# Moving the token operands V, the table loads and one variance within each half of a fused token-mixing kernel

## The chip, the cores and the metric

One core of a Trainium2 chip (trn2) runs the whole program in one launch. The metric is device time in microseconds, median of several runs. Five engines take part: TensorE (PE, with its weight loads PEld), VectorE (DVE), ScalarE (ACT), GpSimd (POOL) and SyncE (SP, which here only issues transfers).

## The reference

Three layers on 32 sequences of 256 positions and 256 channels, each of the last two followed by a layer norm:

```python
# token layer (S4-like): a kernel made of powers of dA
V = exp(log_dA[:, :, None] * arange(L))          # h, n, l
h = 2.0 * real(einsum('chn,hnl->chl', C * B, V))
# attention layer (RWKV): norm, W_tm, a recurrence over time, norm, W_cm, relu^2, W_cp
h = layernorm(h + attn(h))
# ffn: silu gate, two 1024 x 1024 layers with gelu, projection
g = silu(tlin(h, w1, s1)) * tlin(h, w2, s2)
g = gelu(tlin(g, h1, sh1)); g = gelu(tlin(g, h2, sh2))
out = layernorm(h + tlin(g, w3, s3))
```

## The kernel before

Time is cut into 32 chunks of 8 positions (256 columns: 32 sequences by 8 positions). Four stages run as a pipeline, with different chunks in flight:

- **a**: the token layer of a chunk, the first norm, the products k, v, r (a_kvr) and the recurrence (the wkv functions). The token products (a_tok, parts t = 0 and 1, lines 1853 to 1864) multiply V, the powers of the modes, with Zb, the weighted input.
- **b**: the channel mixing (b_cm, b_relu, b_cp), and a third norm (mean3, sum3, var3).
- **c**: the ffn on two chunks at once (512 columns): the gate layer c_w with c_gate, the layers c_k and c_h, the projection c_y. Values are split into a high and a low part; GpSimd makes the low parts (c_low, line 740) of what VectorE (c_gate) or ScalarE (c_gelu) wrote.
- **d**: the last norm (d_sum, d_mean, d_center, d_sq, d_sum_sq, d_var, d_rstd, d_out).

A unit is one pass of c over two chunks. It has two halves, j = 0 (c_w and most of c_k) and j = 1 (the rest of c_k, c_h, c_y). Each half also carries one chunk of a, one of b and one of d. `straight` (line 370) runs 17 units and a closing step. In every engine's block a function `stages(u, j)` writes its order for a half out by hand; the engines meet through semaphores: `after(eng, line, name, n)` waits for step `name` of chunk n. What stands behind a waiting instruction on its engine waits too.

Around the change:

- VectorE makes V of the next chunk, a + 1, in `g_v` (line 1432): for each part t a product (va, 1441), a second product into the scratch tile Vt (vc, 1445), and their sum (vs, 1447). `stages` calls g_v(a + 1, 0) behind wkv_bb (line 1782) and g_v(a + 1, 1) at the end of the half (line 1801). va of part 0 waits for the tables (ld_a) and for the token products of chunk a.
- Vt is also sq4 (line 295), into which ScalarE squares the last norm's values (d_sq, line 1085). So vc of part 0 waits for d_sum_sq, and d_sq for vs1.
- The tables for V and for GpSimd's g_modes (pq and cin, one buffer) are loaded by `load_a` (line 485): eight transfers on SyncE, which wait for zs1 and vc1 of the chunk before. `stages` of SyncE (line 572) calls it first in every half, before the weights wcs (load_m, load_q) and the ring of ffn weights (stream).
- TensorE's `stages` (line 2062): in j = 0 the order is w(0), means, w(1), d_mean, w(2, 3), variances of b and a, w(4, 5), d_var, w(6, 7), then k; at the end mean3, k(6), var3 and tok(). In j = 1 it is k(7, 0), the three means, k(7, 1), h(0, 0), the three variances (line 2095), h(1, 0) and so on.
- ScalarE's `stages` (line 1094): d_rstd (line 1141) stands ahead of b_rstd3 (line 1143). The Ln and Exp of a norm leave an approximate rstd that VectorE refines (newton).
- The gates: c_gate(m) (line 1619) multiplies two PSUM banks into gt, and casts them to G; w(m + 2) waits for gate m's product, k(0, 0) for all eight casts.

Of the kernel before, what the change touches and what calls it, by code (L numbers as in the profile page):

```python
# [20 lines left out]
ALU = mybir.AluOpType  # L21
# [70 lines left out]
def build(nc, c_in, log_dt, a_re, a_im, b_ri, par, w_tm, w_cs, w1, w2, h1, h2, w3, out, tpq, wlo):  # L92
    ctx = ExitStack()
    with ctx:
# [354 lines left out]
        def _(eng):  # L449
# [122 lines left out]
            def stages(u, j, lows=False):  # L572
                a, b, d = of_half(u, j)
                if a is not None and more(a):
                    load_a(a + 1)
                if b is not None:
# [12 lines left out]
                if j == 1:  # L589
                    stream(u, lows, "h3")  # L590
                if b is not None:
                    load_m(b, 3)
                    load_q(b, 2)
# [46 lines left out]
            eng.wait_ge(tab_pool, 3)  # L640
            put_pass(4)
            for r in range(RING):
                eng.wait_ge(put_h[r], 16 * ((NPIECE - 2) // RING))
# [266 lines left out]
        def _(eng):  # L910
# [174 lines left out]
            def d_sq(n, p):  # L1085
                after(eng, d_vec, "xc", n)
                after(eng, g_vec, "vs1", min(beside(n), CH - 1))
                eng.activation(sq4, hres[:, slot(n)], ACT.Square).then_inc(*d_act.step("sq"))
# [5 lines left out]
            def stages(u, j):  # L1094
# [43 lines left out]
                if j == 1 and a is not None:  # L1138
                    a_rstd(a, ap)
                if d is not None:  # L1140
                    d_rstd(d, dp)
                if prev is not None:
                    b_rstd3(prev, prev % 2)
                if j == 0 and a is not None:
# [93 lines left out]
        def _(eng):  # L1238
# [192 lines left out]

            def g_v(n, t):

                v = outer(V[:, t])
                vt = outer(Vt[:].rearrange("p c (x l) -> p (c x) l", l=P))
                if t == 0:
                    eng.wait_ge(ld_a, 128 * (n + 1))
                    after(eng, a_pe, "tok1", n - 1)
                elif isinstance(n, int) and n == 0:
                    after(eng, o_pe, "tok", 0)  # L1440
                eng.tensor_tensor(v, powers_of(t, 0), steps_of(t, 42), ALU.mult).then_inc(*g_vec.step(f"va{t}"))  # L1441
                if t == 0 and d_beside(n - 1) is not None:
                    after(eng, d_pool, "sum_sq", d_beside(n - 1))
                after(eng, g_vec, f"va{t}", n)
                eng.tensor_tensor(vt, powers_of(t, 16), steps_of(t, 32), ALU.mult).then_inc(*g_vec.step(f"vc{t}"))
                after(eng, g_vec, f"vc{t}", n)
                eng.tensor_tensor(V[:, t], V[:, t], Vt[:].rearrange("p c (x l) -> p (c x) l", l=P),  # L1447
                                  ALU.add).then_inc(*g_vec.step(f"vs{t}"))

# [34 lines left out]

            def flat(w):
                return w.rearrange("p l t -> p (l t)")

            def wkv_max(n, p):
# [17 lines left out]
            def wkv_bb(n, p):  # L1506
                after(eng, a_act, "lns", n)
                eng.tensor_tensor(t3[:], t3[:], mw[:], ALU.add).then_inc(*a_vec.step("bb"))

                after(eng, a_vec, "bb", n)  # L1510
                for h in range(CT):
                    eng.scalar_tensor_tensor(cur(half(e1[:, 1], h)), prv(half(t3[:], h)), col("w", h), cur(half(kw[:], h)),  # L1512
                                             ALU.add, ALU.subtract).then_inc(*a_vec.step(f"dl{h}"))
                after(eng, a_vec, "dl1", n)
                eng.tensor_scalar(cur(e2[:, 0]), cur(e1[:, 1]), 0.0, None, ALU.max).then_inc(*a_vec.step("mn"))
                eng.tensor_scalar(cur(e1[:, 0]), cur(e1[:, 1]), 0.0, None, ALU.min).then_inc(*a_vec.step("mx"))
# [210 lines left out]
            def stages(u, j):  # L1727
# [11 lines left out]
                def relu(i):  # L1739
                    if B:  # L1740
                        b_relu(b, i)

                if u and j == 0:
                    c_res(u - 1)
                if B:
                    b_center(b, bp)
# [3 lines left out]
                if D:  # L1750
                    d_center(d, dp)
                gates(2, 3, 4, 5, 6, 7)
                if A and j == 0:
# [3 lines left out]
                if D:  # L1757
                    d_out(d, dp)
                if A and j == 1:
                    a_norm(a, ap)  # L1760
# [18 lines left out]
                if A:  # L1779
                    wkv_bb(a, ap)  # L1780
                    if more(a):
                        g_v(a + 1, 0)
                relu(3)
# [13 lines left out]
                if a == CH - 1:  # L1797
                    after(eng, x_vec, "x1s", CH - 1)
                    eng.tensor_copy(x1w[:, 1, :, NT], x1_first[:]).then_inc(*o_vec.step("fix"))
                if A and more(a):  # L1800
                    g_v(a + 1, 1)
                if B and j == 1:
# [8 lines left out]
        def _(eng):  # L1811
# [250 lines left out]
            def stages(u, j, lows=False):  # L2062
# [32 lines left out]
                def variances():  # L2095
                    if B:
                        b_var(b, bp)
                    if A:
                        a_var(a, ap)
                    if D:  # L2100
                        d_var(d, dp)

# [26 lines left out]
                if j == 0:  # L2129
# [11 lines left out]
                    if A:  # L2141
                        a_var(a, ap)
                    w(4, 5)
                    if D:
                        d_var(d, dp)
                    w(6, 7)
                    k(0, 0)
# [22 lines left out]
                else:  # L2170
# [4 lines left out]
                    variances()  # L2175
                    h(1, 0)
                    h(0, 1)
                    h(1, 1)
# [141 lines left out]
```

## Time and profile before

| | |
|---|---|
| median of 3 runs | 2358.1 us (2357.86 to 2358.82) |
| the profiled execution's own time | 2351.85 us |
| its span, first to last instruction | 2350.1 us |
| busy TensorE / VectorE / ScalarE / GpSimd | 2196.7 / 1805.4 / 1190.8 / 1081.3 us |
| mean granted TensorE clock | 0.974 of full speed |
| chain of waits by engine | PE 65%, DVE 16%, POOL 8%, issue 6%, ACT 4% |

The busy times are of the profiled execution. An engine's idle time is put down to what released it: "[1.98 <-DVE V L1447]" behind an instruction says that its engine stood idle for 1.98 us before it, until line 1447 on VectorE had written V. The granted clock is 1.00 at 2.4 GHz and 0.50 at 1.2 GHz.

### The profile page before, as it was taken

What the parts mean: (1) busy time and instruction counts of PE and PEld (TensorE: products, weight loads), DVE (VectorE), ACT (ScalarE), POOL (GpSimd) and SP (SyncE); (2) the same over time, 40 slices, a digit from 0 to 9 for tenths busy, and PEclk for the clock granted to TensorE, in tenths of its full rate; (3) what the DMA queues carried; (4) which work ended last, traced back from release to release, by engine and by line L of the source; (5) the groups of instructions that cost most, each with busy time, mean ns of one, the idle gap of its engine ahead of it and who ended that gap; (6) DMA issues with size and microseconds to landing.
All of it is one profiled execution on the core that took longest, in us unless ns stands there. A gap on an engine that the chain in (4) does not pass through costs nothing.

```text
span 2350.1 us, 29848 instructions
## 1 busy us (share of the span) xinstructions
PE 2196.7 (93%) x9988; PEld 1818.5 (77%) x9988; DVE 1805.4 (77%) x2860; ACT 1190.8 (51%) x1979; POOL 1081.3 (46%) x1067
## 2 busy tenths in 40 slices
PE   7678899999999999999999999999999999999997
PEld 3467778878787887878788887878878787887877
DVE  7677888887787888778788777878877787887512
ACT  5644445555555445555444555544555554445434
POOL 3843444445444444545444444534544453443433
PEclk8789999999999999999999999999999999999999
DMA  9734434444444434434443443344344434433434
GB/s 313 219 113 129 130 112 116 121 121 124 122 118 120 123 113 121 125 112 120 120 121 113 120 130 115 112 120 120 112 121 125 119 113 120 121 112 112 130 112 139
DMA packets 479852, 298.42 MB, mean 127 GB/s; under 512 B 71120, under 2 KB 472656, under 8 KB 479696
## 3 DMA queue, kind: packets, MB, share of 16 engines
q1 hardware_dynamic: 474992, 284.59, 41.4%
q10 hardware_dynamic: 4704, 11.87, 1.4%
q8 instruction: 84, 1.38, 0.2%
q14 instruction: 72, 0.59, 0.1%
HBM read 273.07 MB, written 23.07 MB: 126 GB/s over the span
## 4 chain that ended last, share of the span: by engine, by line
PE 65%; DVE 16%; POOL 8%; issue 6%; ACT 4%; DMA 0%; SPq 0%; ACTq 0%; POOLq 0%; DVEq 0%
PE wide L1813 42%; PE bank L1813 23%; POOL H L746 4%; DVE e L1496 2%; DVE kk L1582 2%; DVE mw L1493 1%; DVE kk L1585 1%; ACT L913 1%; DVE sw L1504 1%; DVE V L1441 1%; DVE V L1447 1%; POOL hs L733 1%; DVE e L1512 1%; DVE gt L1627 1%; ACT e L1023 1%
## 5 line engine op out<-in xcount | busy, mean ns | idle before, releaser
L746 POOL TENSOR_TENSOR G<-gt,G 128x512 fp32r<-128x512 f32 (+1 forms) x272 | 363.2, 1339 | 459.1 <-ACT gt L1082 385.8
L1813 PE MATMUL wide<-G,ring 128*128 128x512 f32 (+1 forms) x2176 | 541.4, 399 | 6.9 <-DVE G L1631 6.6
L1813 PE MATMUL wide<-H,ring 128*128 128x512 f32 (+1 forms) x2176 | 516.0, 389 | 1.8 <-ACT H L1079 1.8
L1813 PEld LDWEIGHTS wide<-G,ring 128*128 128x128 f32 x2176 | 401.2, 194 | 91.2 <-DVE G L1631 13.4
L1813 PEld LDWEIGHTS wide<-H,ring 128*128 128x128 f32 x2176 | 393.9, 189 | 79.4 <-ACT H L1079 5.1
L746 POOL TENSOR_TENSOR H<-gt,H 128x512 fp32r<-128x512 f32 (+1 forms) x136 | 194.2, 1440 | 278.1 <-ACT gt L1082 278.1
L1813 PE MATMUL wide<-hx,ring 128*128 128x512 f32 (+1 forms) x1088 | 266.3, 395 | 4.2 <-issue 2.4
L1813 PE MATMUL bank<-kk,wcs 128*128 128x256 f32 x1024 | 243.1, 380 | 6.4 <-DVE kk L1585 6.4
L1813 PE MATMUL bank<-xn,wcs 128*128 128x256 f32 x1024 | 241.6, 378 | 0.0
L1813 PEld LDWEIGHTS wide<-hx,ring 128*128 128x128 f32 x1088 | 197.5, 189 | 47.0 <-issue 2.6
L1079 ACT ACTIVATE G<-wide,prm 128x512 fp32r<-128x512 f32 (+1 forms) x136 | 89.9, 661 | 260.9 <-PE wide L1813 260.8
L1813 PEld LDWEIGHTS bank<-kk,wcs 128*128 128x128 f32 x1024 | 194.5, 190 | 34.9 <-DVE kk L1585 7.6
L913 ACT ACT_TABLE_LOAD x170 | 218.1, 1283 | 3.0
L1813 PEld LDWEIGHTS bank<-xn,wcs 128*128 128x128 f32 x1024 | 193.1, 189 | 29.6 <-issue 0.2
L1082 ACT ACTIVATE gt<-wide,prm 128x512 f32<-128x512 f32 (+1 forms) x272 | 178.5, 656 | 8.2 <-POOL H L746 8.2
L1813 PE MATMUL bank<-xn,W_tm 128*128 128x256 f32 x768 | 172.9, 382 | 3.7 <-DVE xn L1473 3.7
L1813 PEld LDWEIGHTS bank<-xn,W_tm 128*128 128x128 f32 x768 | 146.6, 191 | 25.7 <-DVE xn L1473 4.4
L1068 ACT ACTIVATE sil<-wide,prm 128x512 f32<-128x512 f32 (+1 forms) x136 | 89.8, 661 | 146.9 <-PE wide L1813 144.0
L1627 DVE SCALAR_TENSOR_TENSOR gt<-wide,prm,sil 128x512 f32<-128x512 f32 (+1 forms) x136 | 97.8, 719 | 76.7 <-ACT sil L1068 76.3
L1582 DVE SCALAR_TENSOR_TENSOR kk<-bank,prm,xpc 128x256 f32<-128x256 f32 x256 | 110.7, 473 | 37.7 <-PE bank L1813 37.2
L1813 PE MATMUL bank<-hs,mean_w 128*128 128x256 f32 x256 | 83.1, 407 | 59.7 <-POOL hs L733 29.4
L1813 PE MATMUL wide<-G,W 128*128 128x512 f32 (+1 forms) x544 | 126.6, 386 | 0.0
(249 smaller groups left out, 3459.0 us busy)
## 6 DMA issues: line engine op xcount, KB each, us to landing
ring<-wlo SPq DMA_DIRECT2D x680, 256.0 KB, 3.2
wcs<-w_cs SPq DMA_DIRECT2D x256, 256.0 KB, 3.6
wlo<-st_hi SPq DMA_DIRECT2D x20, 512.0 KB, 6.5
cin<-c_in SPq DMA_DIRECT2D x64, 128.0 KB, 3.1
st<-h ACTq DMA_DIRECT2D x16, 512.0 KB, 6.0
out<-hres SPq DMA_DIRECT2D x32, 256.0 KB, 3.5
tpq<-tg SPq DMA_DIRECT2D x4, 896.0 KB, 5.4
pq<-tpq SPq DMA_DIRECT2D x62, 52.0 KB, 2.5
```

The costliest lines, as they stand in the source:

```text
L733: eng.tensor_tensor(hs3[:], x2[:, 0], x2[:, 1], ALU.add).then_inc(*b_pool.step("sum3"))
L746: eng.tensor_tensor(split_to(u, i, 1), gt[:, i % 2, 0:width(u)], split_to(u, i, 0), ALU.subtract).then_inc(*c_pool.step(f"l{i}"))
L913: eng.add_instruction(mybir.InstLoadActFuncSet(name=nc.get_next_instruction_name(), act_func_set_id=which, engine=mybir.EngineType.Activat ...
L1023: eng.activation(w, w, ACT.Tanh, bias=halfwu[:, h:h + 1], scale=0.5).then_inc(*a_act.step(f"thy{h}"))
L1068: eng.activation(sil[:, m % 2, 0:width(u)], bank[2 * (m % 2)][:, 0:width(u)], ACT.Silu, scale=col("s1", m)).then_inc(*c_act.step(f"s{m}"))
L1079: eng.activation(split_to(u, i, 0), src, ACT.Gelu, scale=col("sh1" if layer == 1 else "sh2", m)).then_inc(*c_act.step(f"i{layer}{m}"))
L1082: eng.activation(gt[:, i % 2, 0:width(u)], src, ACT.Gelu, scale=col("sh1" if layer == 1 else "sh2", m)).then_inc(*c_act.step(f"g{layer}{m}"))
L1441: eng.tensor_tensor(v, powers_of(t, 0), steps_of(t, 42), ALU.mult).then_inc(*g_vec.step(f"va{t}"))
L1496: eng.scalar_tensor_tensor(cur(half(e1[:, 0], h)), prv(half(mw[:], h)), col("w", h), cur(half(mw[:], h)), ALU.add, ALU.subtract).then_inc( ...
L1582: eng.scalar_tensor_tensor(kk[:, i % 2, h], bank[MIX[i % 2]][:, h * TOK:(h + 1) * TOK], col("cmk", h), xpc[:, h], ALU.mult, ALU.add).then_ ...
L1627: eng.scalar_tensor_tensor(w, bank[2 * (m % 2) + 1][:, 0:width(u)], col("s2", m), sil[:, m % 2, 0:width(u)], ALU.mult, ALU.mult).then_inc( ...
L1813: return eng.matmul(out_, w, x, start=start, stop=stop, **kws)
```

## The change

V is made earlier. In a half j = 0 its six operations for chunk a + 1 are spread behind gates 3 to 7 (va0, vc0, vs0, va1, vc1) and behind d_out (vs1). In a half j = 1 part 0 stands first in VectorE's half and part 1 behind b_center, a_center and d_center. From chunk 3 on the scratch is the WKV tile e1[:, 1] in place of Vt; vc then waits for x1s two chunks back, wkv_bb for vs1, and d_sq no longer for the vs1 of a late chunk. `load_a` is called for a + 2 in the middle of a half, and once more in the opening. TensorE's d_var moves behind w(7) in j = 0 and behind h(1, 0) in j = 1, and ScalarE's b_rstd3 ahead of d_rstd.

```diff
 SyncE, stages
             a, b, d = of_half(u, j)
-                if a is not None and more(a):
-                    load_a(a + 1)
                 if b is not None:
                     load_m(b, 0)
...
                     load_m(b, 2)
                 if j == 1:
                     stream(u, lows, "h3")
+                if a is not None and a + 2 < CH:
+                    load_a(a + 2)
                 if b is not None:
                     load_m(b, 3)
                     load_q(b, 2)
...
             put_pass(4)
+            load_a(3)
 ScalarE
             def d_sq(n, p):
                 after(eng, d_vec, "xc", n)
-                after(eng, g_vec, "vs1", min(beside(n), CH - 1))
+                after(eng, g_vec, "vs1", 2)
...
+                if prev is not None:
+                    b_rstd3(prev, prev % 2)
                 if d is not None:
                     d_rstd(d, dp)
-                if prev is not None:
-                    b_rstd3(prev, prev % 2)
 VectorE
+            def g_v(n, t, *parts):
+                flat_vt = Vt[:].rearrange("p c l -> p (c l)") if n <= 2 else flat(e1[:, 1])[:, 0:QC * P]
+                vt = flat_vt.rearrange("p (q l) -> p q l", l=P)
+                for part in parts or "acs":
+                    if part == "a":
+                        if t == 0:
+                            eng.wait_ge(ld_a, 128 * (n + 1))
+                            after(eng, a_pe, "tok1", n - 1)
...
+                        eng.tensor_tensor(outer(V[:, t]), powers_of(t, 0), steps_of(t, 42),
+                                          ALU.mult).then_inc(*g_vec.step(f"va{t}"))
+                    elif part == "c":
+                        after(eng, g_vec, f"va{t}", n)
+                        if n > 2:
+                            after(eng, x_vec, "x1s", n - 2)
+                        eng.tensor_tensor(outer(vt), powers_of(t, 16), steps_of(t, 32), ALU.mult).then_inc(*g_vec.step(f"vc{t}"))
+                    else:
+                        after(eng, g_vec, f"vc{t}", n)
+                        eng.tensor_tensor(V[:, t], V[:, t], vt, ALU.add).then_inc(*g_vec.step(f"vs{t}"))
...
                 after(eng, a_vec, "bb", n)
+                if n >= 2 and more(n):
+                    after(eng, g_vec, "vs1", n + 1)
 VectorE, stages
+                def v(*parts):
+                    if A and more(a):
+                        for part in parts:
+                            g_v(a + 1, int(part[1]), part[0])
+
                 if u and j == 0:
                     c_res(u - 1)
+                if j == 1:
+                    v("a0", "c0", "s0")
                 if B:
                     b_center(b, bp)
...
-                gates(2, 3, 4, 5, 6, 7)
+                gates(2, 3)
+                if j == 0:
+                    v("a0")
+                gates(4)
+                if j == 0:
+                    v("c0")
+                gates(5)
+                if j == 0:
+                    v("s0")
+                gates(6)
+                if j == 0:
+                    v("a1")
+                gates(7)
+                if j == 0:
+                    v("c1")
+                else:
+                    v("a1", "c1", "s1")
                 if A and j == 0:
                     a_norm(a, ap)
                 if B:
                     b_norm(b, bp)
                 if D:
                     d_out(d, dp)
+                if j == 0:
+                    v("s1")
...
                     wkv_bb(a, ap)
-                    if more(a):
-                        g_v(a + 1, 0)
...
-                if A and more(a):
-                    g_v(a + 1, 1)
 TensorE, stages
             def variances():
...
-                    if D:
-                        d_var(d, dp)
...
-                    w(4, 5)
+                    w(4, 5, 6, 7)
                     if D:
                         d_var(d, dp)
-                    w(6, 7)
                     k(0, 0)
...
                     variances()
                     h(1, 0)
+                    if D:
+                        d_var(d, dp)
                     h(0, 1)
```

## Rows read from the trace of the kernel before

**Rows 1.** Chain of waits in order of time (start, length): kvr products, j = 0.
```profile
302.64 5.18 PE bank L1813 x24
...
710.29 5.18 PE bank L1813 x24
844.62 5.18 PE bank L1813 x24
...
2077.82 5.18 PE bank L1813 x24
```

**Rows 2.** Who waits for whom, TensorE: total us, times, longest.
```profile
PE bank L1813 <- POOL hs L733: 29.4, 17, 5.8
PE bank L1813 <- DVE V L1447: 26.8, 15, 2.0
PE bank L1813 <- POOL hs L757: 21.1, 16, 2.2
```

**Rows 3.** Timeline of TensorE in one unit (start, length, instructions, [idle before]).
```profile
1158.18 1.00 PE L1813 MATMUL bank<-Zb,V 128*128 128x64 f32 x8
1161.16 1.10 PE L1813 MATMUL bank<-Zb,V 128*128 128x64 f32 x8 [1.98 <-DVE V L1447]
1162.08 3.35 PE L1813 MATMUL wide<-G,ring 128*128 128x512 f32 x8
...
1173.01 0.70 PE L1813 MATMUL bank<-hs,mean_w 128*128 128x256 f32 x2 [1.23 <-POOL hs L757]
...
1205.57 1.89 PE L1813 MATMUL bank<-xn,wcs 128*128 128x256 f32 x8
```

**Rows 4.** Busy time by stretch; PEclk, 0.50 here, stands behind POOL.
```profile
1163.20:1164.20 1.00, 1.00 (x4) 0.81 (x3) 0.00 (x0) 0.22 (x1) 0.71 (x2) 0.50 0.25 29
```

**Rows 5.** Timeline of TensorE, border of halves in another unit.
```profile
749.97 1.00 PE L1813 MATMUL bank<-Zb,V 128*128 128x64 f32 x8
751.82 1.10 PE L1813 MATMUL bank<-Zb,V 128*128 128x64 f32 x8 [0.85 <-DVE V L1447]
...
756.03 2.19 PE L1813 MATMUL wide<-G,ring 128*128 128x512 f32 x8
```

**Rows 6.** Timeline, VectorE and GpSimd, end of a half j = 1.
```profile
1214.83 0.68 DVE L1536 SCALAR_TENSOR_TENSOR e<-e 128x512 f32<-128x512 f32 x1
1214.99 1.12 POOL L733 TENSOR_TENSOR hs<-x 128x256 f32<-128x256 f32 x1 [0.63 <-DVE x L1595]
```

**Rows 7.** Timeline, waits of VectorE, and of TensorE for gate 7.
```profile
1173.71 0.42 DVE L1452 TENSOR_TENSOR kk<-kk 128x256 f32<-128x256 f32 x1 [5.60 <-ACT kk L968]
...
1242.30 0.75 DVE L1627 SCALAR_TENSOR_TENSOR gt<-wide,prm,sil 128x512 f32<-128x512 f32 x1 [1.33 <-ACT sil L1068]
...
1248.32 0.75 DVE L1627 SCALAR_TENSOR_TENSOR gt<-wide,prm,sil 128x512 f32<-128x512 f32 x1 [0.65 <-ACT sil L1068]
...
1249.59 5.97 PE L1813 MATMUL wide<-G,ring 128*128 128x512 f32 x25 [0.41 <-DVE G L1631]
...
1250.56 0.62 DVE L1452 TENSOR_TENSOR t<-t 128x256 f32<-128x256 f32 x1 [1.02 <-ACT t L968]
...
1266.14 0.88 DVE L1582 SCALAR_TENSOR_TENSOR kk<-bank,prm,xpc 128x256 f32<-128x256 f32 x2 [1.36 <-PE bank L1813]
```

**Rows 8.** Timeline, VectorE and GpSimd, V at the end of a half j = 0.
```profile
1156.86 1.28 POOL L746 TENSOR_TENSOR H<-gt,H 128x512 fp32r<-128x512 f32 x1
1156.88 1.81 DVE L1441 TENSOR_TENSOR V<-pq 128x512 f32<-128x512 f32 x1
...
1160.52 1.18 POOL L716 TENSOR_TENSOR kk<-x1w 128x256 f32<-128x256 f32 x1
```

**Rows 9.** Timeline of SyncE's queue (start, time to issue).
```profile
1160.82 0.61 SPq L495 DMA_DIRECT2D pq<-tpq  x1
...
1195.12 0.55 SPq L508 DMA_DIRECT2D wcs<-w_cs  x1
```

**Rows 10.** Page, part 6: the loads of the mixing weights, median us to landing.
```profile
wcs<-w_cs SPq DMA_DIRECT2D x256, 256.0 KB, 3.6
```

More of the change, by code:

```diff
@@ L1430, in o_state @@
                 onto(eng.tensor_copy(x1w[:, 1, :, NT], x1_first[:]), o_vec, "x1")
[L1432 to L1448, printed above, removed]
+            def g_v(n, t, *parts):
[6 more added lines that the diff above has]
+                            after(eng, a_pe, "tok1", n - 1)
+                        elif n == 0:
+                            after(eng, o_pe, "tok", 0)
+                        eng.tensor_tensor(outer(V[:, t]), powers_of(t, 0), steps_of(t, 42),
[8 more added lines that the diff above has]
+                        eng.tensor_tensor(V[:, t], V[:, t], vt, ALU.add).then_inc(*g_vec.step(f"vs{t}"))
@@ L1450, in newton, with flat @@
+            def flat(w):
+                return w.rearrange("p l t -> p (l t)")
             def newton(line, n, y, t, tag="", stat=S_ST):
@@ L1483, in a_mix @@
                                              ALU.mult, ALU.add).then_inc(*a_vec.step(f"{name}{h}"))
-            def flat(w):
-                return w.rearrange("p l t -> p (l t)")
             def wkv_max(n, p):
```

## The prediction

> **What bounds the kernel now.** I read the engines' busy time first, then who waits for whom on TensorE, then the chain of waits over the steady part, and last single stretches of the timeline. TensorE is busy nearly throughout (table above), and in the steady part the chain runs mostly through it. The kernel repeats one unit (two halves, j = 0 and j = 1). The kvr products of the j = 0 halves start at 302.64 and, 13 units later, at 2077.82 [rows 1], so a unit takes (2077.82 - 302.64) / 13 = 136.55 us. What a change can win is TensorE's waiting in a unit. Three waits come back in every unit [rows 2]: for hs of L733 (sum3, 29.4 us in 17), for V of L1447 (26.8 us in 15, mean 1.79) and for hs of L757 (the last norm's sum of squares, 21.1 us in 16, mean 1.32). A typical unit [rows 3] shows them at the border between its halves: the first token products at 1158.18, the second only at 1161.16 after 1.98 us of waiting for V, and the last norm's variance at 1173.01 after 1.23 us.
>
> A fourth loss hangs on the second. After the wait for V the eight matmuls of k(7,0) take 3.35 us [rows 3], and the granted clock there is 0.50 [rows 4], that is 1.2 instead of 2.4 GHz. What it costs comes from a unit without it: the one from 710.29 to 844.62 takes 134.33 us [rows 1]; there V kept TensorE waiting 0.85 us [rows 5]. Of the 136.55 - 134.33 = 2.22 us between it and the mean unit, 1.79 - 0.85 = 0.94 are wait, so the low clock costs about 1.28 us a unit. I count from this clean unit.
>
> **The change, part by part.**
>
> *V in the j = 0 half.* The six operations now stand between gates 3 to 7 and behind the norms, so V is complete long before the token products at the end of that half: its 0.85 us in the clean unit goes, and with it the low clock. Term: -0.85. What comes late instead is the gates. Ahead of gate 7 VectorE must fit four operations (va0, vc0, vs0, va1). An operation with two operands in SBUF that isn't held up takes 0.68 us [rows 6], so 2.72. The idle time before gates 4 to 7 is 1.33, then 0.66, 1.08 and 0.65 us the first and the last of the four in [rows 7], 3.72 together, but it doesn't lie evenly: going through gate by gate with 0.68 for each, gates 6 and 7 come 0.2 to 0.3 late. The low parts on GpSimd, which start behind each cast, are pushed by V and hold the next cast up, another 0.3; the d variance no longer stands before w6, which gives 0.25 back. k(0,0) already waits for gate 7's cast 0.41 us [rows 7]. I take +0.56. Ends: -0.25 (all in idle time) and +3.5 (four operations of 1.8, held up as in [rows 8], less the 3.72).
>
> *Behind the gates.* vc1 and vs1, 1.4 us, lie ahead of relu(0), before which VectorE waits 1.36 us for cm(0) [rows 7]; a_norm waits for ScalarE 1.02 us [rows 7]. I take 0; held up by GpSimd to 1.8 each they would cost 3.6 - 1.36 - 1.02 = 1.2, on sum3's wait.
>
> *V in the j = 1 half.* va0, vc0, vs0 stand first, ahead of b_center, a_center and d_center, and va0 waits for the token products of the chunk before. Before, VectorE stood idle here, waiting for b's mean. Now TensorE can run on, but GpSimd works through l14 and the three sums (b, a, d) in just this stretch, and the two share something: a V operation that starts 0.02 us behind a GpSimd operation of 1.28 us takes 1.81 [rows 8], 0.55 past its end, and GpSimd's sum behind V takes 1.18 [rows 8]. Taking turns in this way, counted from the first token product: it ends at 1.89; va0 waits for l14 and ends at 2.9, b's sum at 3.5, vc0 at 4.06, a's sum at 4.7, vs0 at 5.25, d's sum at 5.9. The d mean then lets k(7,1) start at about 6.3. In the clean unit it starts at 756.03 - 749.97 = 6.06 [rows 5], of which 0.85 is the wait already taken off: term +1.09. Ends: 0 (V disturbs nobody) and +2.1 (three held-up operations of 1.81 in series from 1.89 on end at 7.3). b_center at 5.3 is where the clean unit has it, so ScalarE and h(0,0) don't slip.
>
> The Trainium skill (SBUF — State Buffer, section Who interferes with whom) says that a VectorE instruction with two SBUF inputs and a GpSimd instruction that reads SBUF contend, that the first to issue keeps the shared pair for its whole length, and that the other blocks. The trace agrees in [rows 8]. By that rule the change would be worth less wherever V moves beside a busy GpSimd.
>
> Who is first between the gates? VectorE's next operation starts 0.08 us before the end of one it doesn't depend on, and GpSimd's release comes 0.08 behind it: L1536 at 1214.83 runs its 0.68 unhindered, L733 at 1214.99 waits [rows 6]. V's parts depend on operations one gate back, so I let V win.
>
> *The rest of j = 1.* va1, vc1, vs1 go into VectorE's wait for b's rstd, 5.60 us [rows 7]: 0, even at 1.8 each. Without V, the old places (2 us behind wkv_bb, 4 us at the end) are off the path that sets the end, but for the wait counted above.
>
> *The variance of the last norm.* In j = 1 it moves behind h(1,0), eight matmuls of about 1.83 us, longer than the 1.2 us it waited: term -1.2. In j = 0 it only moves behind w6 and w7, counted with the gates. ScalarE's two rstd change places; d_out stands behind b_norm anyway: 0.
>
> *The tables.* SyncE issues load_a's eight transfers, 0.61 us each [rows 9], 5.2 us with gaps, no longer first in a half but behind load_m(b, 2) and, in j = 1, stream h3. They go ahead of load_m(b, 3), load_q(b, 2) and the streams behind them. In j = 1 load_m(b, 3) starts at 1195.12 [rows 9], is used at 1205.57 [rows 3] and lands in 3.6 us [rows 10]: 6.85 us of slack against 5.2 of delay. 0; it becomes a wait if landing takes 1.6 us longer. GpSimd's g_modes and V find their tables half a unit earlier. SyncE's wait for vc1 at the head of a half is gone.
>
> *Waits with one answer.* vc's wait for x1s two chunks back and wkv_bb's for vs1 are both on VectorE's own earlier work; ScalarE's dropped wait in d_sq was long met. 0.
>
> **Sum.** A unit: 134.33 - 0.85 + 1.09 - 1.2 + 0.56 = 133.93, that is 2.62 below 136.55; 14 units give 36.7. Outside them lie one more wait for V (1.8) and two of the moved variance (2.6): 41 us in all. The profiled execution took 2351.85 us, so 2311; it lies 6.25 below the median of the runs, 2358.1, and I forecast the median: 2317.
>
> **Rivals.**
> 1. *GpSimd is first between the gates* and every V operation there takes 1.8. For it: [rows 8]. Against: [rows 6]. Gate 7's cast then ends 3.5 later, k(0,0) waits for all of that, and sum3 gets the 1.2: 3.5 + 1.2 - 0.56 = 4.14 a unit against my sum, 14 x (4.14 - 2.62) - 4 = +17, 2375. It decides once gates and sum3 together cost over 3.5 us a unit. (The Trainium skill's rule above gives this if V issues second.)
> 2. *The low clock stays.* My new waits (0.7 before a's mean, 0.8 before d's) stand just behind the small token matmuls, as the old one did. Its 1.28 a unit comes back, or VectorE's lateness lengthens sum3's wait by as much: 14 x 1.34 + 4 = 23, 2335. Against: the clean unit kept full clock with 0.85.
> 3. *V and GpSimd hardly meet.* Both costs vanish: 2.62 + 1.09 + 0.56 = 4.27 a unit, 64 in all, 2294.
> 4. *No change:* the waits named only move, to sum3 or to cm(3) and cp(2) whose weights come late; 2358. Against it speak sum3's inputs, which don't change, and the slack above.
>
> **How the numbers follow.** Chances: forecast 0.47 (own range 2304 to 2328), rival 1 0.12, rival 2 0.20, rival 3 0.15, rival 4 0.06. The range 2294 to 2350 leaves out rival 1 and 4 and some of the edges. About 0.2% (4.7 us) is what a measurement of this kernel can tell from no change: faster 0.82, same 0.06, slower 0.12.
>
> **What would show it.** Right: TensorE's wait for V is gone from the list, the d wait (L757) all but gone; k(7,0) takes about 2.1 us in every unit; small new waits for hs of L752 and t of L698 behind it; the wait for G of L1631 grows from 0.41 to about 1; kvr starts 134 us apart. Wrong: V's operations between gates at 1.8 us and a wait for G of several us; granted clock 0.5 still behind the token products; waits for cm(3) on a transfer.

## The result, and the profile after

The changed kernel takes 2281.68 us (median of four runs, 2281.03 to 2282.77) against 2357.98 us before (four runs, 2350.75 to 2358.82): ratio 0.968, 95% interval 0.966 to 0.970. That is 76 us less; the prediction said 41 less and a range from 2294 to 2350. The direction was right, and so were the waits that it named; a wait that it had priced at nothing moved too, and the size was wrong.

| profiled execution | before | after |
|---|---|---|
| its own time | 2351.85 us | 2281.82 us |
| busy TensorE / VectorE / GpSimd | 2196.7 / 1805.4 / 1081.3 us | 2174.9 / 1793.4 / 1107.0 us |
| mean granted TensorE clock | 0.974 | 0.983 |

The code is longer now, so lines shift: sum3 is L734 (L733 before), the a sum L699 (L698), the d sum L753 (L752), the d sum of squares L758 (L757), V's three operations L1445, L1451 and L1454 (L1441, L1445, L1447), the gates' cast L1639 (L1631).

The list of who waits for whom, TensorE, after (total us, times, longest):

```profile
PE bank L1842 <- POOL hs L734: 17.3, 17, 5.8
...
PE bank L1842 <- POOL hs L753: 9.6, 15, 1.8
PE wide L1842 <- DVE G L1639: 8.1, 16, 0.6
PE bank L1842 <- POOL t L699: 6.6, 14, 0.7
...
PE bank L1842 <- POOL hs L758: 2.5, 2, 2.2
```

Against [rows 2], the wait for V (26.8 us) is gone, the one for the d sum of squares fell from 21.1 to 2.5, and sum3's from 29.4 to 17.3, which the prediction had left alone. New are 5.3 us more for the d sum (4.3 before) and 6.6 for the a sum (none before); the gates' wait grew by 1.5 (6.6 before).

The chain of waits after, kvr products of the halves j = 0 (start, length):

```profile
296.22 5.27 PE bank L1842 x24
...
824.87 5.29 PE bank L1842 x24
...
957.29 5.25 PE bank L1842 x24
...
2016.21 5.29 PE bank L1842 x24
```

A unit takes (2016.21 - 296.22) / 13 = 132.31 us against 136.55 [rows 1], and but for the first (131.50) any two neighbours lie about 132.4 apart: there is no longer a cheap unit and a dear one. The border of the halves, TensorE's timeline after (compare [rows 3]):

```profile
1128.50 1.90 PE L1842 MATMUL bank<-Zb,V 128*128 128x64 f32 x16
1130.21 2.10 PE L1842 MATMUL wide<-G,ring 128*128 128x512 f32 x8
...
1133.24 0.70 PE L1842 MATMUL bank<-t,mean_w 128*128 128x256 f32 x2 [0.45 <-POOL t L699]
1134.38 0.70 PE L1842 MATMUL bank<-hs,mean_w 128*128 128x256 f32 x2 [0.44 <-POOL hs L753]
...
1141.30 0.59 PE L1842 MATMUL bank<-hs,mean_w 128*128 128x256 f32 x2
```

All sixteen token products run in one piece, k(7,0) takes 2.10 us where it took 3.35, and the d variance (1141.30) waits for nothing. Busy time by stretch after, at this border and behind it (PEclk is the third figure from the end):

```profile
1128.50:1130.50 2.00, 2.00 (x18) 1.98 (x17) 0.00 (x0) 1.31 (x4) 0.89 (x1) 1.00 0.38 113
1130.50:1132.50 2.00, 2.00 (x10) 1.42 (x8) 1.96 (x2) 1.11 (x1) 2.00 (x3) 1.00 1.04 282
```

The granted clock is 1.00, that is 2.4 GHz, where it was 0.50 [rows 4]. Taking the granted clock us by us from 300 to 2080, the profiled execution of before ran at half clock at nine of its halves' borders, and the shares missing from full clock add up to 20.5 us; in the one after they add up to 0.

**Where the 70 us of the profiled executions went.** Gone: V 26.8, low clock 20.5, d sum of squares 18.6, sum3 12.1, and smaller waits for the squared keys, for xn and for issue 8. Come in their place: a and d sums 11.9, gates 1.5, and small ones, none over 1.3, 4 together. That is 86 - 17.4, about 69 us. Of the low clock's 20.5 the table above has a second measure: TensorE's busy time fell by 2196.7 - 2174.9 = 21.8.

Sum3 is the surprise. The stretch ahead of it, before, first VectorE, then GpSimd, then TensorE:

```profile
1146.52 1.36 DVE L1525 TENSOR_TENSOR_SCAN aw<-e 128x576 f32<-128x576 f32 x1
...
1150.20 1.01 DVE L1595 SCALAR_TENSOR_TENSOR x<-rr,x 128x512 f32<-128x512 f32 x1
...
1146.74 5.62 POOL L746 TENSOR_TENSOR H<-gt,H 128x512 fp32r<-128x512 f32 x3 [11.71 <-ACT gt L1082]
1152.32 1.17 POOL L733 TENSOR_TENSOR hs<-x 128x256 f32<-128x256 f32 x1
...
1153.54 0.70 PE L1813 MATMUL bank<-hs,mean_w 128*128 128x256 f32 x2 [1.47 <-POOL hs L733]
```

and the same after:

```profile
1116.82 1.36 DVE L1533 TENSOR_TENSOR_SCAN aw<-e 128x576 f32<-128x576 f32 x1
...
1120.52 1.00 DVE L1603 SCALAR_TENSOR_TENSOR x<-rr,x 128x512 f32<-128x512 f32 x1
...
1118.00 4.67 POOL L747 TENSOR_TENSOR H<-gt,H 128x512 fp32r<-128x512 f32 x3 [11.71 <-ACT gt L1083]
1122.64 1.17 POOL L734 TENSOR_TENSOR hs<-x 128x256 f32<-128x256 f32 x1
...
1123.86 0.70 PE L1842 MATMUL bank<-hs,mean_w 128*128 128x256 f32 x2 [0.53 <-POOL hs L734]
```

Sum3's input x is ready at 1151.21 before, but GpSimd begins sum3 only at 1152.32, behind three low parts of the ffn. VectorE's scan had started 0.22 us ahead of the first of them and ran for 1.14 us into it, and that first one alone took 2.21 us. After, V's part 0 no longer stands between wkv_bb and this scan, the scan runs 1.18 us ahead of the low part, overlaps it by 0.18, and the first takes 1.27; each of the other two takes 1.74 or 1.75 in both traces, so the whole difference between 5.62 and 4.67 lies in the one that meets the scan. ScalarE's wait for these buffers (8.2 us in 14 before) is gone too. The work VectorE lost in that place bought GpSimd a microsecond per unit, and TensorE waited for GpSimd. The input x came earlier too: it is ready 4.47 us behind the start of the low parts before and 3.52 after. But sum3 begins 1.11 us behind x in the one and 1.12 in the other, when the third low part ends, so in neither kernel is x what it waits for last.

### The profile page after: what moved, and what is told of

Same layout as the page of the kernel before. It is cut to its first block, busy times and chain, and to the rows that moved or that the text cites. A ratio compares the mean times of both kernels' runs of the same rounds, so it can differ in the third digit from the quotient of the medians.

```text
span 2280.1 us, 29909 instructions
## 1 busy us (share of the span) xinstructions
PE 2174.9 (95%) x9988; PEld 1800.4 (79%) x9988; DVE 1793.4 (79%) x2860; ACT 1186.7 (52%) x1979; POOL 1107.0 (49%) x1067
## 3 DMA queue, kind: packets, MB, share of 16 engines
q8 instruction: 83, 1.36, 0.2%
## 4 chain that ended last, share of the span: by engine, by line
PE 61%; DVE 17%; POOL 11%; issue 6%; ACT 5%; DMA 0%; SPq 0%; POOLq 0%; DVEq 0%; ACTq 0%
PE wide L1842 38%; PE bank L1842 23%; POOL H L747 3%; POOL G L747 3%; DVE e L1502 2%; DVE gt L1635 2%; DVE kk L1590 2%; DVE G L1639 2%; DVE mw L1499 1%; ACT L914 1%; DVE sw L1510 1%; POOL hs L734 1%; POOL hs L753 1%; POOL hs L739 1%; DVE e L1520 1%
## 5 line engine op out<-in xcount | busy, mean ns | idle before, releaser
L747 POOL TENSOR_TENSOR G<-gt,G 128x512 fp32r<-128x512 f32 (+1 forms) x272 | 385.4, 1419 | 423.5 <-ACT gt L1083 370.5
L1842 PE MATMUL wide<-G,ring 128*128 128x512 f32 (+1 forms) x2176 | 529.1, 392 | 8.3 <-DVE G L1639 8.1
L1842 PE MATMUL wide<-H,ring 128*128 128x512 f32 (+1 forms) x2176 | 522.1, 391 | 2.3 <-ACT H L1080 2.3
L1842 PEld LDWEIGHTS wide<-G,ring 128*128 128x128 f32 x2176 | 391.3, 189 | 88.3 <-DVE G L1639 15.1
L747 POOL TENSOR_TENSOR H<-gt,H 128x512 fp32r<-128x512 f32 (+1 forms) x136 | 184.9, 1373 | 257.0 <-ACT gt L1083 257.0
L1080 ACT ACTIVATE H<-wide,prm 128x512 fp32r<-128x512 f32 (+1 forms) x136 | 89.3, 657 | 51.1 <-PE wide L1842 50.9
```

The costliest lines, as they stand in the source:

```text
L747: eng.tensor_tensor(split_to(u, i, 1), gt[:, i % 2, 0:width(u)], split_to(u, i, 0), ALU.subtract).then_inc(*c_pool.step(f"l{i}"))
L1080: eng.activation(split_to(u, i, 0), src, ACT.Gelu, scale=col("sh1" if layer == 1 else "sh2", m)).then_inc(*c_act.step(f"i{layer}{m}"))
L1842: return eng.matmul(out_, w, x, start=start, stop=stop, **kws)
```

## The experiments

Each ratio is against the kernel before, timed on the same chip, where its median was 2358.31 us (experiments 1 to 4), 2354.36 (5 to 8) and 2360.00 (9 to 11). 'The changed kernel' is the one after; it was not timed again beside them, so a difference to its 2281.68 us is uncertain by a few us more.

**1. The old place of V part 0, with ballast.** Three two-operand operations into a tile that nobody reads, behind wkv_bb in the halves j = 0.

```diff
                 if A:
                     wkv_bb(a, ap)
+                    if j == 0 and more(a):
+                        for _ in range(3):
+                            did(eng.tensor_tensor(dump[:], flat(wdec[:])[:, 0:QC * P], flat(wdec[:])[:, 0:QC * P], ALU.max))
```

> Three operations of the size of V's part 0 (two operands in SBUF, 128x512, constant data into an unused tile) stand behind wkv_bb in the 15 halves j = 0 in which V is made; all else as changed. Theory A (V's part 0 at that place had pushed VectorE's scan onto GpSimd's low part l10, and so sum3): TensorE's wait for sum3 goes from 0.53 back to about 1.46 us in these halves, 15 x 0.93 = 14 us, about 2296 us. Theory B (sum3's wait fell because TensorE itself comes later to it, by the waits at k(0,0) and kvr): the wait stays near 0.53 and the time within 2 us of 2281.7.

Measured: 2298.46 us (2295.69 to 2301.39), ratio 0.9745 (0.973 to 0.976). Timelines of that kernel (VectorE, GpSimd, TensorE):

```profile
1125.56 1.36 DVE L1534 TENSOR_TENSOR_SCAN aw<-e 128x576 f32<-128x576 f32 x1
...
1125.72 5.66 POOL L748 TENSOR_TENSOR H<-gt,H 128x512 fp32r<-128x512 f32 x3 [11.72 <-ACT gt L1084]
...
1132.57 0.70 PE L1846 MATMUL bank<-hs,mean_w 128*128 128x256 f32 x2 [1.52 <-POOL hs L735]
```

The scan is back on the low part (0.16 us ahead of it), the three low parts take 5.66, sum3's wait is back at 1.52 per unit (31.5 us in 17). With nothing but VectorE's time in that place restored, 17 us of the gain go. In the traces 14.2 us of that are sum3's wait (17.3 to 31.5) and 2 us are small waits elsewhere: the sum3 term is shown. No other part of the change makes it: the wait is 17.4 us with the variance put back (experiment 2) and with the tables put back (experiment 4), and 29.4 with the variance alone (experiment 5).

**2. The d variance back in its old place**, in the changed kernel.

```diff
-                    w(4, 5, 6, 7)
+                    w(4, 5)
                     if D:
                         d_var(d, dp)
+                    w(6, 7)
 j = 1
                     variances()
-                    h(1, 0)
                     if D:
                         d_var(d, dp)
+                    h(1, 0)
 ScalarE
-                if prev is not None:
-                    b_rstd3(prev, prev % 2)
                 if d is not None:
                     d_rstd(d, dp)
+                if prev is not None:
+                    b_rstd3(prev, prev % 2)
```

> Only the variance of the last norm goes back, on TensorE and ScalarE, in both halves. Theory A (its place is worth what it waited): the wait for hs of L757 (L758) comes back with about 1.0 to 1.2 us in each half j = 1, and w6, w7 start 0.25 later with no effect or up to 0.25: 15 x 1.1 = 16 to 20 us, about 2299. Theory B (the wait was only there because V had held TensorE up, and goes elsewhere): below 5 us.

Measured: 2300.11 us (2297.97 to 2301.45), 18.4 us more than the changed kernel; the wait for the d sum of squares is 16.4 us in 16 again. No low clock comes back with it: the missing shares are 0 there as well.

**3. All of V behind d_center in j = 1.**

```diff
-                if j == 1:
-                    v("a0", "c0", "s0")
                 if B:
                     b_center(b, bp)
...
-                    v("a1", "c1", "s1")
+                    v("a0", "c0", "s0", "a1", "c1", "s1")
```

> In a half j = 1 all six operations of V stand behind d_center; nothing stands first. Theory A (V beside the three sums on GpSimd is what keeps TensorE waiting for t of L699 and hs of L753, 0.45 + 0.43 us): both waits go, 14 x 0.88 = 12 us, about 2269. Theory B (those two waits are ScalarE's copy and GpSimd's own pace after the token products): they stay, 2281, or VectorE is late for b_norm and it is slower.

Measured: 2282.02 us (2280.92 to 2284.49), no change. TensorE's list:

```profile
PE bank L1840 <- DVE xn L1482: 13.0, 14, 2.0
...
PE bank L1840 <- POOL hs L753: 4.3, 3, 1.8
```

The waits for the a and d sums go as expected, and a wait for xn, a_norm's result, takes their place. V's last operation ends just late enough that the d output then starts at 1146.53, behind a GpSimd low part of 1146.10, and takes 1.67 us. In the changed kernel it started at 1146.18, 0.01 us ahead of the low part, and took 0.69. Experiment 9 returns to it.

**4. The tables first in the half again.**

```diff
             def stages(u, j, lows=False):
                 a, b, d = of_half(u, j)
+                if a is not None and more(a):
+                    load_a(a + 1)
...
-                if a is not None and a + 2 < CH:
-                    load_a(a + 2)
 opening
-            load_a(3)
```

> load_a(a + 1) is first in a half again; V stays early. Theory A (the earlier load is what makes V first in a half possible): in j = 1 va0 waits for its tables, some 6 us behind the token products, b_center behind it, and TensorE waits 3 to 6 us a unit: 2325 to 2370. Theory B (the tables arrive in time anyway): within 3 us of 2281.7.

Measured: 2372.48 us (2371.09 to 2374.33), ratio 1.006 (1.004 to 1.007): slower than before, and 2 us above the range of theory A. Its list of waits, VectorE's and TensorE's:

```profile
DVE V L1444 <- DMA pq<-tpq: 125.2, 14, 9.8
...
PE wide L1841 <- ACT H L1079: 75.8, 14, 7.1
```

V stands at the head of VectorE's half, so a table 8.66 us late (at 1180.79) holds b_center and all behind it; TensorE then waits 4.92 us for H, and low clock follows (the missing shares are 37.6). So the load's earlier place is the condition for V's; what it is worth without V's was not run.

**5. The d variance alone, on the kernel before.** The edit is that of experiment 2 the other way round.

> The kernel before with one part of the change alone: the variance sums of the fourth norm (d) run on TensorE behind two more tiles of W (or of Wk), and ScalarE takes the third norm's root ahead of the fourth's; V, its scratch and the table loads stay as they were. Theory A (the prediction's term: a plain wait of 1.18 us per unit goes, and nothing behind it is late): TensorE's wait for hs of the fourth norm's squares, 21.1 us in 16 before, falls under 3 us and the others stay (sum3 29 us, V 27 us, low clock): 2358 - 1.18 x 15 = 2340 us, about as much as putting it back cost in the changed kernel (18.4 us). Theory B (the wait only travels: the 1.2 us that TensorE is earlier are lost in the V wait or in sum3): V or sum3 grows by 15 us and the time is 2355 us or more.

Measured: 2316.28 us (2306.33 to 2326.71), ratio 0.984 (0.980 to 0.989), 38 us less than the kernel before beside it, about twice what theory A gave. TensorE's list:

```profile
PE bank L1813 <- POOL hs L733: 29.4, 17, 5.9
PE bank L1813 <- DVE V L1447: 23.1, 15, 2.0
...
PE bank L1813 <- POOL hs L757: 2.5, 2, 2.2
...
PE wide L1813 <- DVE G L1631: 0.4, 2, 0.2
```

In the profiled execution 18.6 us go at the d sum of squares, 3.7 at V and 6.2 at the gates, and the clock's missing shares fall from 20.5 to 8.5: 40.5 us together, of 40.1 that the span lost. Only the first was expected. TensorE's timeline shows why the gates' wait goes:

```profile
1237.24 0.59 PE L1813 MATMUL bank<-hs,mean_w 128*128 128x256 f32 x2
1237.49 7.91 PE L1813 MATMUL wide<-G,ring 128*128 128x512 f32 x32
```

The d variance now stands between w(7) and k(0,0). Its two matmuls fill the place where TensorE had waited 0.41 us for gate 7's cast, and all 32 matmuls behind it run in one piece. So the d variance is worth 18 us where V is already early, and 38 where V is late. The parts share losses, the low clock above all (12.0 of these us): V without the variance (experiment 2) is worth 58, the variance alone 38, both together 76, not 96. Why a wait for V of the same 2 us is less often followed by low clock here (three of the eight such waits up to 2080) was not found out.

**6. No V between the gates.** In j = 0 all six operations behind d_out.

```diff
                 gates(2, 3)
-                if j == 0:
-                    v("a0")
                 gates(4)
...
                 if j == 0:
-                    v("s1")
+                    v("a0", "c0", "s0", "a1", "c1", "s1")
```

> The changed kernel, but in the halves j=0 none of the six operations on V stands between gate tiles: all six run one after the other behind the output of the fourth norm, where the last one stands now. Theory A (the place between the gates costs only the 0.53 us per unit that TensorE waits for G, against 0.41 before): the G wait falls from 8.1 us in 16 to about 6, nothing else is late: about 2280 us, within 4 us of the changed kernel. Theory B (the place between the gates is needed, because behind them VectorE has no spare time ahead of the mixes and relu(0)): six operations of 0.68 to 1.1 us, less the five that left the gates' stretch, push the mixes, relu(0) and the key, value and receptance products late by 1 to 3 us per unit, TensorE waits there 14 to 45 us more: 2295 to 2325 us.

Measured: 2307.49 us (2307.04 to 2308.42), 26 us more than the changed kernel: theory B.

```profile
PE bank L1832 <- DVE kk L1593: 23.5, 30, 1.3
...
PE wide L1832 <- DVE G L1639: 0.3, 2, 0.2
```

The 8 us of waiting at the gates go, 23.5 us of waiting for the squared keys come, and sum3's wait grows by 4.6. Of the two places tried for all of V, the idle time between gates is much the cheaper one.

**7. a_norm ahead of d_out**, in addition to experiment 3.

```diff
                 if B:
                     b_norm(b, bp)
+                if A and j == 1:
+                    a_norm(a, ap)
                 if D:
                     d_out(d, dp)
                 if j == 0:
                     v("s1")
-                if A and j == 1:
-                    a_norm(a, ap)
```

> The changed kernel with all six operations on V of the halves j=1 behind the centering of the fourth norm (as in the run with six behind), and there also the first norm's scaling ahead of the fourth norm's output on VectorE. Theory A (the half-start waits cost 0.88 us per unit in the changed kernel, and with six behind they came back only because the first norm's scaling stood behind the fourth's output, two operations of 1.5 and 1.7 us that GpSimd held up): the waits for t and hs stay away, the 0.81 us for xn goes too, 2282 - 0.88 x 14 = about 2270 us. Theory B (the time that GpSimd holds VectorE there is the same whichever operation stands first, or the next wait is as long): xn or another wait of 0.5 us or more per unit remains, 2277 to 2285 us.

Measured: 2318.76 us (2317.37 to 2319.82), 37 us more than the changed kernel; both theories missed. TensorE's timeline:

```profile
1163.07 3.02 PE L1840 MATMUL bank<-xn,wcs 128*128 128x256 f32 x8 [2.53 <-DVE hs L1463]
```

and the granted clock there, by stretch:

```profile
1165.00:1167.00 2.00, 2.00 (x6) 1.58 (x5) 1.70 (x5) 0.00 (x0) 2.00 (x2) 0.50 0.35 131
```

The d norm's step reads its variance out of a PSUM bank that the next mixing product wants, so d_out had a reader behind it after all: TensorE waits 2.5 us for that read (32.0 us in 13), and in eight units then runs at half clock, as it did behind V.

**8. Sum3 ahead of tile 12's low part on GpSimd**, in the changed kernel.

```diff
-                lows(*((10, 11, 12) if j == 0 else (20, 21)))
+                lows(*((10, 11) if j == 0 else (20, 21)))
                 if b is not None:
                     b_sum3(b, b % 2)
+                if j == 0:
+                    lows(12)
+                if b is not None:
                     b_sum_sq3(b, b % 2)
```

> The changed kernel with one move on GpSimd: in the halves j=0 the third norm's sum (sum3) runs ahead of the low part of tile 12 instead of behind it. In the trace of the changed kernel x2 is ready at 1121.52, the three low parts hold GpSimd from 1118.00 to 1122.64, and TensorE waits 0.53 us for sum3. Theory A (sum3's wait is the queue of low parts ahead of it on GpSimd, and that is how the change shortened it, from 1.46 to 0.53 us, without any of its inputs being touched): the wait for hs of sum3 falls from 17.3 us in 17 to about 9, 2282 - 0.53 x 15 = about 2274 us. Theory B (sum3 waits for x2 on VectorE, and the change made x2 earlier): the wait stays within 0.15 us per unit of what it is, 2280 to 2284 us; or tile 12's low part, now 1.2 us later, stops ScalarE's buffers and TensorE in turn: 2285 us and more.

Measured: 2268.62 us (2268.52 to 2270.38), ratio 0.9635 (0.961 to 0.966), 13 us less than the changed kernel. GpSimd's timeline:

```profile
1110.89 2.98 POOL L747 TENSOR_TENSOR H<-gt,H 128x512 fp32r<-128x512 f32 x2 [11.70 <-ACT gt L1086]
1114.50 1.12 POOL L734 TENSOR_TENSOR hs<-x 128x256 f32<-128x256 f32 x1 [0.63 <-DVE x L1606]
1115.58 1.73 POOL L747 TENSOR_TENSOR H<-gt,H 128x512 fp32r<-128x512 f32 x1
```

Sum3 now starts when x is there, the unit's wait for it is gone (9.4 us in 3 are left, before the first full unit): theory A. It gave 8 us of the 13. In the profiled executions TensorE's busy time is 6.0 us shorter as well (2168.9 against 2174.9), 3.4 of it by less low clock before the first full unit; where the rest comes from is open.

**9. Five of V behind d_center, the sixth behind relu(0)**, in j = 1, on top of experiment 8.

```diff
-                if j == 1:
-                    v("a0", "c0", "s0")
...
-                    v("a1", "c1", "s1")
+                    v("a0", "c0", "s0", "a1", "c1")
...
                 if j == 1:
                     relu(0)
+                    v("s1")
```

> The run with sum3 ahead of tile 12's low part (2268.6 us) and, in the halves j=1, five of the six operations on V behind the centering of the fourth norm and the sixth behind relu(0). Theory A (six behind gained nothing only because the sixth made the second norm's scaling 0.37 us later than its root, and the fourth's output then lost its place to GpSimd's low part that starts at 1146.10): with five in between the fourth's output starts ahead of that low part, the waits for t and hs (0.45 and 0.44 us per unit) are gone and none for xn comes: 2268.6 - 0.88 x 14 = about 2256 us. Theory B (the time per unit is set elsewhere in this half, by the chain from the mean through the root to the first norm's scaling, which no longer has any slack): xn or hs is waited for 0.5 us or more per unit, 2265 us and more; a wait on the key's bank as with the first norm's scaling ahead would give 2300 us.

Measured: 2258.16 us (2256.77 to 2260.47), ratio 0.957 (0.955 to 0.958): theory A. This is the fastest kernel of the study, 23 us below the change. In TensorE's list only what comes at the two ends of the run is left of the waits at the border:

```profile
PE bank L1844 <- POOL hs L734: 9.4, 3, 5.9
...
PE bank L1844 <- POOL hs L753: 4.3, 3, 1.8
```

So experiment 3 failed by one operation (1.11 us there, 0.68 behind relu(0)), which lost the d output its turn ahead of GpSimd.

**10. Three of V between the gates**, on top of experiment 8: a1, c1 and s1 behind d_out.

```diff
                 gates(6)
-                if j == 0:
-                    v("a1")
                 gates(7)
-                if j == 0:
-                    v("c1")
-                else:
+                if j == 1:
                     v("a1", "c1", "s1")
...
-                    v("s1")
+                    v("a1", "c1", "s1")
```

> The run with sum3 ahead of tile 12's low part (2268.6 us), but in the halves j=0 only three operations on V stand between gate tiles; the other three run behind the output of the fourth norm. Theory A (each operation between the gates makes the gate that TensorE waits for a little later, and three behind the norms still find time ahead of relu(0)): the wait for G falls from 0.53 us per unit towards 0.1 and relu(0) is not waited for: about 2262 us. Theory B (behind the norms VectorE has no time left, as with all six there, where 23.5 us in 30 waits for the squared keys came): a wait for the squared keys of 0.3 us or more per unit: 2272 to 2285 us.

Measured: 2267.82 us (2266.92 to 2270.69), the same as experiment 8. The gate TensorE waited 0.53 us for keeps it 0.17:

```profile
1207.77 5.98 PE L1841 MATMUL wide<-G,ring 128*128 128x512 f32 x25 [0.17 <-DVE G L1642]
```

The gates' wait falls by 6 us (8.4 to 2.0 in the lists), of which the time shows at most 2. No wait of 0.3 us per unit for the squared keys came, so neither theory holds. TensorE's busy time is 3.9 us longer than in experiment 8 (2172.8 against 2168.9), which is where the rest went; why is open.

**11. Sum3 ahead of tile 12's low part, alone on the kernel before.** The edit is that of experiment 8.

> The kernel before with one move alone: on GpSimd, in the halves j=0, the third norm's sum (sum3) ahead of tile 12's low part. Theory A (the wait for sum3 that the prediction left as it was is the queue of three low parts, 5.62 us from 1146.74 to 1152.36; x2 is ready at 1151.21): sum3 runs 1.1 us earlier, TensorE's wait for it falls from 1.47 to about 0.4 us per unit (29.4 us in 17 to 13 or less), 2358 - 1.07 x 14 = about 2343 us, or less where the low clock behind the waits goes too. Theory B (what is won there is lost in the wait for V behind it, which is set by VectorE): the V wait grows from 26.8 us to 38 or more and the time stays within 4 us of 2358 us.

Measured: 2337.68 us (2337.28 to 2341.62), ratio 0.991 (0.989 to 0.9925). TensorE's list:

```profile
PE bank L1816 <- DVE V L1450: 30.5, 15, 2.1
...
PE bank L1816 <- POOL hs L733: 14.3, 17, 5.9
```

Sum3's wait halves, V's grows by 3.7 of those 15 us. The medians lie 22 us apart, the profiled executions 14; low clock in the runs of before makes up at least part of the difference (mean granted clock 0.968 to 0.972 there, 0.973 to 0.976 here). So the wait that the prediction carried through unchanged was to be had by one move on GpSimd all along.

## Why the prediction came out where it did

In the profiled executions the change was to bring 41 us and brought 70, and the median was taken 6.25 us too high on top of that.

**Right.** The wait for V goes, and the low clock with it in every unit (the clean unit was the right place to count from). The start of j = 1 went as the prediction had played it through, VectorE's timeline, then GpSimd's, after:

```profile
1130.51 0.93 DVE L1445 TENSOR_TENSOR V<-pq 128x512 f32<-128x512 f32 x1 [3.21 <-PE bank L1842]
1131.47 1.12 DVE L1451 TENSOR_TENSOR e<-pq 128x512 f32<-128x512 f32 x1
1132.63 1.11 DVE L1454 TENSOR_TENSOR V<-V,e 128x512 f32<-128x512 f32 x1
...
1130.85 1.19 POOL L717 TENSOR_TENSOR kk<-x1w 128x256 f32<-128x256 f32 x1
1132.01 1.18 POOL L699 TENSOR_TENSOR t<-xw 128x256 f32<-128x256 f32 x1
1133.15 1.17 POOL L753 TENSOR_TENSOR hs<-hres 128x256 f32<-128x256 f32 x1
```

Counted from the first token product at 1128.50, va0, b's sum, vc0, a's sum, vs0 and d's sum end at 2.94, 3.54, 4.09, 4.69, 5.24 and 5.82 us, each within 0.1 of the prediction's figure, and k(7,1) starts at 6.23 where it had 6.3. So who holds whom could be played through from the rows of before.

The d variance: -1.2 per unit plus 2.6 us outside, 19.4 in all, against 18.4 in experiment 2 and 18.6 us of waiting in the trace. Who is first between the gates, VectorE's timeline, then GpSimd's, after:

```profile
1209.84 0.68 DVE L1451 TENSOR_TENSOR e<-pq 128x512 f32<-128x512 f32 x1
...
1209.99 1.68 POOL L747 TENSOR_TENSOR G<-gt,G 128x512 fp32r<-128x512 f32 x1 [0.36 <-DVE G L1639]
```

V starts 0.15 us ahead and runs its 0.68; the low part pays and takes 1.68 (1.31 without V beside it, at 1201.29). The rule of the Trainium skill that the prediction named (SBUF — State Buffer, Who interferes with whom) agrees on who pays. Rivals 1, 2 and 4 fall: in this unit no operation on V between the gates but the first (1.22 us at 1207.26, behind d's sum of squares) was held, no low clock followed the new waits, sum3's wait fell, and TensorE waited for the weights wcs once, for 0.4 us.

**The step that failed** is in the paragraph on the rest of j = 1: "Without V, the old places (2 us behind wkv_bb, 4 us at the end) are off the path that sets the end", and, under rival 4, "sum3's inputs, which don't change". Sum3 was carried at 0; it gave 0.93 us per unit (1.46 to 0.53), 12.1 us in the waits of the trace and 17 us when experiment 1 took it back. Its input x did change, by 0.95 us against the low parts, but what sum3 waits for is its engine's queue: the 2 us on VectorE decided whether the scan was all but over when GpSimd's low part began, and sum3 stands behind three low parts. The prediction weighed GpSimd against VectorE wherever V arrives and nowhere that V leaves.

**Terms that were mis-sized.** The gates: +0.56 per unit, measured +0.12 (TensorE's wait 0.41 to 0.53). Two parts are in it: the moved variance takes away all of the 0.41, where the prediction had 0.25 (experiment 5 leaves 0.4 us of this wait in all), and V brings 0.53 (experiment 6, without V between the gates, leaves 0.3 in all). The casts took up to 0.74 us, and most of that the idle time absorbed. The half's start in j = 1: +1.09, measured 0.45 + 0.44 = 0.89 in waits. With sum3 that is 0.93 + 0.44 + 0.20 = 1.57 per unit, 22 us over 14 units (133.93 - 132.31 = 1.62 measured). Outside the units 4.4 us were counted; before, what lies outside 14 units is 2350.1 - 14 x 136.55 = 438.4 us, after 2280.1 - 14 x 132.31 = 427.8: 10.6 us, so 6 more. These 28 us are the 29 that the profiled executions differ from the sum by. Of the 10.6, 6.4 lie ahead of the first of these units, which starts at 296.22 instead of 302.64; there the waits for the squared keys, for xn and for issue became fewer, and why is open.

**The step to the median.** The forecast added the 6.25 us between the profiled execution of before and the median of its runs. Runs of before spread from 2338 to 2364 us in this study, the four of the changed kernel lie within 2 us of each other. The granted clock varies with it: of the seven runs of before beside experiments 5 to 8, the shortest (2337.98 us) has a mean of 0.978 and the longest (2360.25) one of 0.972, and 0.006 of 2350 us is 14 of the 22 between them. A loss that varies from run to run and that the change removes should not have been carried into the forecast: with it gone, the profiled execution's sum, 2311, was the better number to give, still 29 us too high.

Rival 3, that V and GpSimd hardly meet, gave 2294 and was the nearest, but not for its reason: they do meet (0.89 us at the half's start, low parts of 1.68 between the gates).

## What to carry to other kernels

When work leaves a place on an engine, ask what moves up into it and whom that was holding, as carefully as one asks whom it will hold where it arrives: here 2 us of VectorE's work, gone from a place ahead of a scan, gave GpSimd's queue back a microsecond, as much as the wait for V that the move was made against took in the clean unit. Parts of a change that remove neighbouring waits are not additive while a common loss (here the low clock) hangs on both; time each part alone and with the other. And a queue written by hand has a cheap move in it wherever a consumer on the critical path stands behind work that nobody waits for, as sum3 did behind tile 12's low part: 13 us on the changed kernel, and on the one before 22 by the medians or 14 by the profiled executions.

## What the runs showed of the hardware that was not expected

- VectorE's scan over 576 positions (1.36 us) holds a GpSimd operation as the two-operand elementwise ones do: a low part that came 0.22 us behind it took 2.21 us, one that came 1.18 us behind it 1.27.
- Which of the two starts first sets who pays, and hundredths of a microsecond go with it: V took 0.68 and the low part 1.68 between the gates, where V came 0.15 us first, against V 1.81 and the low part 1.28 where V came 0.02 us behind [rows 8]. In the changed kernel the d output, 0.01 us ahead of a low part, took 0.69 and the low part 1.84; in experiment 3, 0.43 us behind one, it took 1.67.
- Half clock followed waits of TensorE of 2 to 2.5 us at two quite different places (V in the kernel before, the bank of the d variance in experiment 7), though not every one: of eleven waits of 1.97 or 1.98 us for V between 300 and 2080 in the trace of before, nine were followed by it, and of twelve waits of about 2.53 in experiment 7, eight.
